# Value mixing of a gated matrix memory: one head's 17 columns per matmul in place of a span of four heads

### What does this kernel compute?

```python
D = jnp.exp(log_D - max_log_D)
qk = jnp.einsum('bhsd,bhtd->bhst', qh, kh) / jnp.sqrt(jnp.float32(dh))
C = qk * D
normalizer = jnp.maximum(jnp.abs(jnp.sum(C, axis=-1, keepdims=True)), jnp.exp(-max_log_D))
h = jnp.einsum('bhst,bhtd->bhsd', C / (normalizer + EPS_BACKEND), vh)
...
h_norm = (h - mean) / jnp.sqrt(var + EPS_NORM)
```

### What does the change do?

The constant and the padding of `vd` go, and each matmul of `mix` streams and writes the 17 columns of its own head. The number of matmuls, their weights and their order stay.

```diff
-MIX_WINDOW = 4
...
                 pool.memset(m.vd[:, :, :, W:W + 1], 1.0)
-                pool.memset(m.vd_flat[:, NT * H * (W + 1):], 0.0)
...
                         for b in range(2):
                             c = slice(b * S, b * S + S)
-                            last = pe.matmul(out_bank[t % 2][c, h * (W + 1):(h + MIX_WINDOW) * (W + 1)],
-                                             cT[t % 2][c, h], m.vd_flat[c, first:first + MIX_WINDOW * (W + 1)],
-                                             start=True, stop=True)
+                            last = pe.matmul(out_bank[t % 2][c, h * (W + 1):(h + 1) * (W + 1)], cT[t % 2][c, h],
+                                             m.vd_flat[c, first:first + W + 1], start=True, stop=True)
                     last.then_inc(mixed, 1)
...
-    m.xnT, m.vd_flat = sb("xnT", [P, NT, P]), sb("vd", [P, (NT * 8 + MIX_WINDOW - 1) * 17])
+    m.xnT, m.vd_flat = sb("xnT", [P, NT, P]), sb("vd", [P, NT * 8 * 17])
```

### What does the profiler show before the change?

The page is one execution under the profiler, slowest core; times in us unless marked ns, Lnnn a source line. Parts: engine busy times, 40 slices in busy tenths (PEclk is TensorE's granted clock), DMA queues, the critical chain, the costliest instruction groups (busy, mean ns, idle before and its releaser), DMA issues. The chain is left out here.

```text
span 1668.1 us, 34095 instructions; the slowest of 8 cores (1639.7 to 1668.1 us)
## 1 busy us (share of the span) xinstructions
PE 1412.0 (85%) x13783; PEld 1061.1 (64%) x13783; DVE 916.1 (55%) x1773; ACT 860.1 (52%) x1499; POOL 594.1 (36%) x632
## 2 busy tenths in 40 slices
PE   5789995999999999998899999699970778497686
PEld 4456664888888888886676666477750555255363
DVE  6535566132132132132688888779798666474473
ACT  6634445354354354352887777432986432263361
POOL 5046656245252252250332333273000400182471
PEclk9768887999999999998999999989995789598798
DMA  6111120000000000000000000000202420000000
GB/s 181 48 27 31 31 79 23 1 1 0 1 1 0 1 1 1 1 1 13 21 16 20 15 21 10 2 1 1 114 19 94 124 79 1 13 2 14 13 9 19
DMA packets 33415, 43.75 MB, mean 26 GB/s; under 512 B 15422, under 2 KB 22380, under 8 KB 32492
## 3 DMA queue, kind: packets, MB, share of 16 engines
q1 hardware_dynamic: 32108, 41.47, 8.4%
q10 hardware_dynamic: 1152, 0.11, 0.1%
HBM read 34.25 MB, written 5.24 MB: 24 GB/s over the span
## 5 line engine op out<-in xcount | busy, mean ns | idle before, releaser
L1011 DVE TENSOR_TENSOR early_w<-A,early_s 128x512 f32<-128x512 f32 x16 | 11.1, 692 | 327.6 <-PE A L917 327.6
L841 POOL TENSOR_TENSOR l0f_hid_lo<-l0f_value,l0f_hid_hi 128x512 fp32r<-128x512 f32 x64 | 85.6, 1345 | 208.6 <-ACT l0f_hid_hi L958 206.1
L1703 POOL TENSOR_TENSOR l1x_kx<-l1x_kT,l1x_head_of 128x512 f32<-128x512 f32 x64 | 66.6, 1040 | 186.6 <-PE A L1873 147.2
L846 POOL TENSOR_TENSOR l0f_mid_lo<-l0f_value,l0f_mid_hi 128x512 fp32r<-128x512 f32 x64 | 82.5, 1290 | 78.2 <-ACT l0f_mid_hi L965 78.2
L1734 DVE TENSOR_REDUCE l1x_top<-A 128x16 f32<-128x1024 f32 x64 | 78.2, 1222 | 33.7 <-PE A L1873 33.7
L589 DVE TENSOR_TENSOR memory_cT<-A,memory_decay 128x512 f32<-128x512 f32 x64 | 44.2, 690 | 77.3 <-PE A L715 77.2
L726 PE MATMUL B<-vd,memory_cT 64*64 64x68 f32 x2048 | 86.6, 244 | 0.0
L726 PEld LDWEIGHTS B<-vd,memory_cT 64*64 64x64 f32 x2048 | 77.0, 153 | 13.1 <-issue 13.1
L1940 PE MATMUL B<-l1x_vd,l1x_pT 128*64 128x54 f32 x2048 | 73.2, 224 | 10.9 <-ACT l1x_vd L1816 10.5
L1831 ACT ACTIVATE l1x_prob<-l1x_prob,l1x_scale 128x1024 f32<-128x1024 f32 x64 | 73.5, 1149 | 15.3 <-DVE l1x_prob L1739 13.6
L1940 PEld LDWEIGHTS B<-l1x_vd,l1x_pT 128*64 128x64 f32 x2048 | 65.7, 138 | 22.4 <-ACT l1x_vd L1816 13.6
(11 more groups left out here) (549 smaller groups left out, 4224.3 us busy)
## 6 DMA issues: line engine op xcount, KB each, us to landing
l1f_spill<-l1f_work SPq DMA_DIRECT2D x6, 768.0 KB, 3.3
X<-in_x SPq DMA_DIRECT2D x16, 256.0 KB, 10.7
gates_ctxT<-in_ctxT SPq DMA_DIRECT2D x4, 1024.0 KB, 6.3
memory_ctxT<-in_ctxT SPq DMA_DIRECT2D x16, 256.0 KB, 2.7
l1x_ctxT<-in_ctxT SPq DMA_DIRECT2D x16, 256.0 KB, 2.6
l1f_after_x<-l1f_spill SPq DMA_DIRECT2D x4, 768.0 KB, 7.2
early_h<-in_l0f_h SPq DMA_DIRECT2D x2, 1024.0 KB, 9.1
l1f_after_low<-l1f_spill SPq DMA_DIRECT2D x2, 768.0 KB, 8.0
```

Source lines behind the costliest of these rows:

```text
L841: pool.tensor_tensor(hid[j][LO][:, o], value[j][:, o], plain(hid[j][HI][:, o]), ALU.subtract)\
L846: pool.tensor_tensor(mid[j][LO][:, o], value[j][:, o], plain(mid[j][HI][:, o]), ALU.subtract)\
L1703: pool.tensor_tensor(kx[t % 2][:], k[:, :, None, :].broadcast_to([P, 2, E, S]), head_of_4[:, None, :, None].broadcast_to([P, 2, E, S]), AL ...
```

### How fast was the old version?

| what | value |
|---|---|
| time, median of 3 | 1658.38 us |
| profiled execution | 1669.85 us; span of its slowest core (core 4) 1668.1 us |
| spans of all cores | 1639.7 to 1668.1 us |
| busy on core 4, share of the span | PE 85%, PEld 64%, DVE 55%, ACT 52%, POOL 36% |
| memory stage, core 4, 98 to 254.6 us | PE busy 153.2 us, granted clock 0.82 |
| same 156.6 us, other seven cores | granted clock 0.85 to 0.94 |
| 98 to 232 us | clock 0.83 and 0.84 on cores 4 and 5, 0.96 to 1.00 on the others |
| core 4, 130 to 202 us | granted clock 0.81, PE busy nearly throughout |
| core 4 around one gap | 236 to 240: 1.00; PE idle for 1.84 us before 240.76; 240.5 to 250.5: 0.50; from 251: 1.00 |
| core 4, feed-forward stage, 284 to 292 us | PE idle about 1.7 us in all, clock 1.00 throughout |
| `mix` (L726) on core 4 | PE 86.6 us, mean 244 ns; PEld 77.0 us |

### What did the forecast say?

The prediction took TensorE to bound the memory stage. It added 45 us for 14 of 32 pairs of tiles at clock 0.50, less some 3 us of streaming, giving 1700 us, with a range of 1645 to 1755 us.

### Faster or slower?

Run time went up by 4.9%.

The kernel after the change takes 1736.79 us (median of 5 runs), the kernel before, in the same runs, 1654.12 us: a ratio of 1.0493 with a 95% interval of 1.0466 to 1.052, 83 us more. One run of the five, at 1837.66 us, was disturbed and does not enter the ratio.

A forecast was written before the change was run, and what follows sets the result against it.

The forecast's parts named there:

- The streaming was hidden: Memory stage's mix: weight loads set the limit and streaming hides behind them, so fewer columns save 0 to 7 us.
- a similar stage: Later attention stage: 32 mixing matmuls with 64 stationary columns take 1.07 us with 54 columns, against 1.10 us here.
- 0 to 0.11 us a tile: Memory stage's mix: saving from 51 columns fewer, at most a straight-line 0.11 us a tile, 7 us over 64 tiles.
- The clock was lost: Memory stage: with a quarter of the mix's streaming, the clock falls to 0.50 in part of the stage.
- one gap of 1.84 us: Memory stage before the change: after this gap the clock fell to 0.50 and stayed there some 9 us.
- TensorE was to look idle: Memory stage: thinner streaming in the mix, half of the stage's time, makes TensorE look idle often enough to lose clock.
- 14 of 32 pairs of tiles: Memory stage: this many pairs run at 0.50, each 3.24 us longer, 45 us in all, less some 3 us streaming.
- price for the loss of the whole stage: Memory stage: all pairs of tiles at granted clock 0.50 would add 104 us.

### Why was the prediction right, and where its size was off?

**The main cause.** The change costs 83 us (1654.12 to 1736.79 us) because with a quarter of the columns streamed TensorE runs the memory stage at a granted clock of 0.50, 1.2 GHz, on all eight cores, where it had 0.83 to 1.00 before. On a core that had held 1.00 from 98 us on, the stretch from the first mixing weight load to the last grew from 137.6 to 220.6 us, by 83.0 us; the feed-forward stage behind it kept its length (444.9 and 445.0 us).

**The streaming was hidden, as forecast.** The prediction read from a similar stage, where 54 columns cost nearly as much as 68, that the weight loads limit the mix, and allowed 0 to 0.11 us a tile. Measured at 1.00 with dense work added, the 17-column mix takes 1.04 us a tile against 1.10 us with 68: 0.06 us, 4 us over 64 tiles. At 0.50 it takes 1.83 us against 2.01 us. So dropping three quarters of the columns saves a twentieth to a tenth of the mix's time. The runs show that up to 68 columns hardly limit the mix; that the weight loads do is argued, not shown by a run of its own.

**The clock was lost, as forecast.** The clues were that this stage fell to 0.50 after one gap of 1.84 us, while the dense feed-forward stage kept 1.00 through one of 1.71 us. The way there was forecast less well: TensorE was to look idle, but the profile after the change shows PE, TensorE's matmuls, busy in 134.0 of 134.0 us at 0.50. What thinned was the streaming inside busy time. The Trainium skill says in "TensorE: Matmul & The Clock Gate", Part 1, that "the default state is throttled, and activity releases the throttle"; the runs agree in so far as the stage begins at 0.50 in both kernels and dense work lifted it, but a full busy share in the profile did not.

**The step that missed is how much of the stage loses the clock.** The prediction took 14 of 32 pairs of tiles to fall to 0.50, a count that rested on no row: 14 x 3.24 = 45 us less 3, and 1700 us. All 32 pairs lost it, and the time, 1736.79 us, lay in the upper part of the range of 1645 to 1755. That it lay inside was in part luck. The prediction's own price for the loss of the whole stage, 104 us, would have put the time at the top of the range or beyond; measured, it was 83 us, 21 us less. Of these, 12 us are the narrow mix: it saves 0.18 us a tile at 0.50, so a pair takes 7.08 us after the change and not the 7.45 us of 68 columns. The other 9 us are an estimate from the timelines of the core that had held 1.00. The lines of two of the 32 pairs are done ahead of the first mix, which leaves 30 full pairs in the stretch (some 4 us). And before the change the first tile still ran at 0.50 there, and a few waits came in between, so the stretch took some 5 us more than undisturbed pairs of 4.21 us make.

**What the runs leave standing.** With spans of two heads (34 columns) and the memory laid out as before, the kernel took 1737.86 us with the clock at 0.50: neither the layout nor the number 17 is the cause. With 51 columns the cores differed: some were late to gain the clock, and six runs took 1670 to 1801 us. A burst of 40 dense matmuls at the stage's start raised the clock, which fell back three to nine microseconds later with TensorE busy throughout (1741.03 us): the stage cannot hold the clock, and that it starts at 0.50 does not decide. With 32 dense matmuls in every tile the same narrow mix ran at 1.00 in every tile from 232 us on: narrow matmuls can run at full clock beside that much dense work. Two attempts to give the clock back with less failed: four scattered 320-column matmuls a tile (1855.52 us) and the old number of columns split into 17 and 119 (1835.22 us), both at 0.50. So the old number of columns in a tile is not enough by itself to keep the clock. That thinning the streaming of this mix loses it is shown; what exactly the clock follows stays open.

### What carries over to other kernels?

Columns that a matmul streams beyond what it needs can cost almost nothing, so that cutting them gains almost nothing, and they can be what keeps the clock up: here taking them away was worth some 4 us at full clock and cost 83 us. Before thinning a matmul, read the granted clock of its stage, on every core, and look at what a single gap does to it; a busy share of 100% says nothing about the clock, as TensorE was busy throughout at 0.50 and, with dense work added, at 1.00. Trying to win the clock back with filler has a price of its own: the one amount that sufficed here cost 285 us.

### What did the runs show that was not expected?

- The clock fell at full busy share: three to nine microseconds after a dense burst, by core, TensorE was back at 0.50 without an idle moment in its records.
- In the run with 32 dense matmuls a tile the granted clock, once raised, was 0.81 until about 190 us on cores 0 to 3 and until about 232 us on cores 6 and 7, and 1.00 on cores 4 and 5. The Trainium skill describes, in "TensorE: Matmul & The Clock Gate", Part 1, a peak-current limiter that takes a whole die to 13/16 of the clock, 0.81, once three of its cores run dense matmuls, for as long as the load lasts. The value agrees; but here two cores of a die stood at 0.81 while the other two had 1.00, and the level rose to 1.00 on all cores with the same work going on, as it did from 232 to 440 us.
- Half of the matmuls with 119 columns, half with 17, stream as many columns as an even 68, and yet the mix took 3.37 us in place of 2.01 us, both at 0.50.
